# State space stage of a four-layer kernel: taps folded into the input weights, products in token-major form, outputs in channel-major form

**Trace summary.** How to read it: one execution, slowest core, us unless ns; L and a number is a source line. 1 busy time by engine, 2 the same in 40 slices (tenths; PEclk the granted TensorE clock), 3 DMA queues, 4 the chain that set the end, 5 groups by cost and what they waited for, 6 DMA issues and landing times.

```text
span 650.7 us, 11069 instructions; the slowest of 8 cores (638.5 to 650.7 us)
## 1 busy us (share of the span) xinstructions
PE 567.7 (87%) x4068; PEld 417.0 (64%) x4068; DVE 412.8 (63%) x775; ACT 384.2 (59%) x826; POOL 210.9 (32%) x253
## 2 busy tenths in 40 slices
PE   4789999999597979999999999999894259958997
PEld 3678888888434536777888888775451124636775
DVE  2587888989344546667777676556746855414565
ACT  4277787787624746776766565746564322126895
POOL 3344464656303320232322222421039225100123
PEclk9789999999987999999999999998997557556999
DMA  8300000000000000000000001045000000000000
GB/s 219 129 2 3 2 3 3 2 2 3 2 12 4 2 1 1 2 2 1 1 2 1 1 1 68 1 106 190 0 2 0 0 0 0 1 1 0 2 1 17
DMA packets 7021, 12.75 MB, mean 20 GB/s; under 512 B 3784, under 2 KB 5408, under 8 KB 6584
## 3 DMA queue, kind: packets, MB, share of 16 engines
q1 hardware_dynamic: 6968, 12.04, 6.2%
HBM read 11.52 MB, written 0.26 MB: 18 GB/s over the span
## 4 chain that ended last, share of the span: by engine, by line
PE 73%; DVE 11%; ACT 6%; issue 4%; POOL 2%; DMA 1%; PEldq 1%; PEld 1%; SPq 1%; DVEq 0%; POOLq 0%; ACTq 0%
PE ps L296 10%; PE ps L297 9%; PE ps L298 9%; PE ps L839 5%; PE ps L599 5%; PE ps L633 5%; PE ps L620 3%; PE ps L610 2%; PE ps L1036 2%; PE ps L1053 2%; PE ps L681 1%; PE ps L720 1%; POOL prob L1994 1%; DVE xc L1463 1%; PE ps L568 1%
## 5 line engine op out<-in xcount | busy, mean ns | idle before, releaser
L2027 POOL TENSOR_SCALAR prob<-prob,rsum 128x128 f32<-128x128 f32 (+3 forms) x64 | 47.8, 747 | 135.3 <-DVE rsum L1310 135.3
L292 DVE TENSOR_TENSOR pTl<-ps,pTh 128x512 fp32r<-128x512 f32 (+2 forms) x96 | 50.4, 553 | 48.1 <-ACT pTh L1786 47.9
L1623 ACT ACTIVATE od<-ps 32x256 f32<-32x256 f32 x128 | 48.0, 375 | 33.5 <-PE ps L633 32.3
L1786 ACT ACTIVATE pTh<-ps 128x512 fp32r<-128x512 f32 (+2 forms) x96 | 43.6, 490 | 26.4 <-PE ps L839 25.1
L1966 POOL TENSOR_TENSOR prob<-prob,sum 128x512 f32<-128x512 f32 x32 | 34.4, 1076 | 71.0 <-DVE sum L1151 71.0
L1777 ACT ACTIVATE prob<-ps,nmax 128x128 f32<-128x128 f32 (+3 forms) x64 | 47.6, 744 | 8.4 <-DVE nmax L1303 8.0
L1303 DVE TENSOR_REDUCE nmax<-ps 128x1 f32<-128x128 f32 (+3 forms) x64 | 48.0, 749 | 0.2 <-PE ps L829 0.2
L292 DVE TENSOR_TENSOR moe_hl<-moe_h,moe_hh 128x512 fp32r<-128x512 f32 x48 | 34.9, 728 | 20.2 <-ACT moe_hh L1848 18.5
L839 PE MATMUL ps<-ident,prob 128*128 128x128 f32 x288 | 43.2, 277 | 0.9 <-POOL prob L2027 0.8
L633 PE MATMUL ps<-probT,vw 64*128 64x128 f32 x512 | 38.1, 289 | 4.0 <-ACT vw L1614 3.9
L599 PEld LDWEIGHTS ps<-k,qm 64*64 64x64 f32 x1024 | 33.7, 139 | 11.5 <-issue 11.5
(11 more groups left out here) (309 smaller groups left out, 1505.3 us busy)
## 6 DMA issues: line engine op xcount, KB each, us to landing
moe_w<-in_moe_w SPq DMA_DIRECT2D x2, 2048.0 KB, 13.2
X<-in_x SPq DMA_DIRECT2D x4, 512.0 KB, 8.3
wqkvT<-in_wqkv SPq DMA_DIRECT2D x1, 1536.0 KB, 9.6
moe_w<-in_moe_w SPq DMA_DIRECT2D x2, 512.0 KB
wmaskf<-in_wmask SPq DMA_DIRECT2D x1, 768.0 KB, 6.8
wproj<-in_wproj SPq DMA_DIRECT2D x1, 512.0 KB, 9.8
phi_low<-pg SPq DMA_DIRECT2D x4, 64.0 KB, 1.9
out<-XO SPq DMA_DIRECT2D x1, 256.0 KB, 2.3
```

The costliest lines, as they stand in the source:

```text
L292: return eng.tensor_tensor(dst, whole, high.bitcast(F32), ALU.subtract)
L1623: ins = act.activation(od[r, n % 2, :, :, :].rearrange("p h s q -> p s h q"), own, ACT.Copy)
L2027: pool.tensor_scalar(pr, pr, rsum2[:, s % 4:s % 4 + 1], 1.0, ALU.mult, ALU.mult).then_inc(nm_done, 1)
```

**Timings so far.**

| what | value |
|---|---|
| time before, median of 3 runs | 654.43 us (652.43 to 655.04) |
| profiled execution, slowest core (core 1), first to last instruction | 650.7 us |
| span of the other cores | 638.5 to 650.2 us |
| TensorE busy | 567.7 us (87%) |
| VectorE / ScalarE / GpSimd busy | 412.8 / 384.2 / 210.9 us |
| mean granted TensorE clock, core 1 | 0.908 of full speed |

**Computes.**

```python
# D_MODEL 128, D_INNER 256, D_STATE 32, NHEADS 8, HEADDIM 32, D_CONV 4, CONV_DIM 320
xn = _rmsnorm(x, norm_w, jnp.finfo(x.dtype).eps)
zxbcdt = jnp.einsum('bld,ed->ble', xn, W_in)
z = zxbcdt[..., :D_INNER]
xBC = zxbcdt[..., D_INNER:D_INNER + CONV_DIM]
dt = zxbcdt[..., -NHEADS:]
xpad = jnp.pad(xBC, ((0, 0), (D_CONV - 1, 0), (0, 0)))
conv = sum((xpad[:, k:k + L, :] * conv_w[:, k] for k in range(D_CONV))) + conv_b
xBC = jax.nn.silu(conv)
xs = xBC[..., :D_INNER].reshape(Bsz, L, NHEADS, HEADDIM)
Bm = xBC[..., D_INNER:D_INNER + D_STATE]
Cm = xBC[..., D_INNER + D_STATE:]
dt = jax.nn.softplus(dt + dt_bias)
dA = jnp.exp(dt * -jnp.exp(A_log))
def step(state, inp):
    dA_t, dt_t, B_t, C_t, x_t = inp
    state = state * dA_t[:, :, None, None] + (dt_t[:, :, None] * x_t)[..., None] * B_t[:, None, None, :]
    y = jnp.einsum('bhpn,bn->bhp', state, C_t)
    return (state, y)
_, ys = jax.lax.scan(step, init, (tm(dA), tm(dt), tm(Bm), tm(Cm), tm(xs)))
y = jnp.moveaxis(ys, 0, 1) + Dp[None, None, :, None] * xs
y = y.reshape(Bsz, L, D_INNER)
y = _rmsnorm(y * jax.nn.silu(z), gnorm_w, 1e-05)
return x + jnp.einsum('ble,de->bld', y, W_out)
```

**Patch.** The taps are multiplied into the input weights on GpSimd during the first expert stage (`folded`), and the folded weights, the gate's weights and the bias are split into high and low parts there. TensorE then forms projection and taps at once, as 4 shifted products in three parts each, token-major for the blocks (no turning) and channel-major for B and C. The gate is projected channel-major. Cumulated decays, the state of the first four blocks (one accumulation), B-C products and the skip are formed for all blocks at once or accumulated in place; the diagonal products have their operands exchanged, so that the output is channel-major and is never turned. The mean square is a product with ones, applied after the outward product, in two halves. The outward weights are scaled by `gnorm_w` ahead of time. The norm ahead of the stage no longer ends a stage. Of the 8 experts of the last stage, 2 instead of 5 have the low parts of their weights made before it. The removed lines stand in the functions above; of the diff here are its added and unchanged lines, in the order TensorE, VectorE, ScalarE, GpSimd. Here `XBC` is 320, `LEAD` 3, `BEFORE5` 2, `BEFORE_A` 4, `HIGH_AT` 10.

```diff
...
+                a = small["a"]
+                def steps(i):
+                    pe.wait_ge(xr_done, i + 1)
                     for m in range(4):
...
+                        at = LEAD + m * P
+                        mm = pe.matmul(ps[:, 4, (4 * i + m) * NH:(4 * i + m + 1) * NH], xr[:, i, at:at + P], wdt[:], start=True, stop=True)
                     mm.then_inc(dt_mm, 1)
...
+                def conv(i):
+                    h, m = divmod(i, 4)
+                    pe.wait_ge(xrl_ready, h + 1)
+                    wait(pe, cv_out, i - 3)
+                    dst = ps[:, i % 4, 0:DI + DS]
+                    pe.matmul(dst, ones_r[:], cbias[:, 0:DI + DS], start=True, stop=False)
+                    for tap in range(TAPS):
+                        x, w = slice(m * P + tap, (m + 1) * P + tap), slice(tap * XBC, tap * XBC + DI + DS)
+                        mm = in_parts(pe, dst, xrh[:, h, x], xrl[:, h, x], taps_h[:, w], taps_l[:, w], start=False, stop=(tap == TAPS - 1))
+                    mm.then_inc(cv_mm, 1)
+                def conv_bc():
+                    for tap in range(TAPS):
+                        x, w = slice(tap, tap + HALF), slice(tap * XBC + DI, (tap + 1) * XBC)
+                        mm = in_parts(pe, ps[0:2 * DS, 7, :], taps_h[:, w], taps_l[:, w], xrh[:, 1, x], xrl[:, 1, x],
+                                      start=(tap == 0), stop=(tap == TAPS - 1))
+                    mm.then_inc(bc_mm, 1)
+                def project_z():
+                    pe.wait_ge(xo_left, 1)
                     for r in range(2):
...
+                        w = slice(Z_AT + r * P, Z_AT + (r + 1) * P)
+                        mm = in_parts(pe, ps[:, 5 + r, :], taps_h[:, w], taps_l[:, w], xrh[:, 1, LEAD:], xrl[:, 1, LEAD:])
+                    mm.then_inc(z_mm, 1)
+                def sums():
+                    pe.wait_ge(a_ready, 1)
+                    flat = a[:].rearrange("p c h -> p (c h)")
+                    pe.matmul(ps[:, 4, 64:128], after[:], flat, start=True, stop=False)
+                    for d in range(1, OWN0):
+                        pe.matmul(ps[:, 4, 64:64 + (OWN0 - d) * NH], ones[:], flat[:, d * NH:OWN0 * NH], start=False, stop=(d == OWN0 - 1))
+                    pe.matmul(ps[:, 4, 128:128 + OWN0 * NH], ones[:], flat[:, OWN0 * NH:], start=True, stop=True).then_inc(cum_mm, 1)
+                def entering():
+                    pe.wait_ge(sz_out, 1)
+                    pe.wait_ge(wide_ready, 1)
+                    for r in range(2):
+                        for j in range(OWN0):
+                            mm = pe.matmul(ps[:, 5 + r, j * P:(j + 1) * P],
+                                           a_wide[:, j, r * P:(r + 1) * P], upto[:], start=True, stop=True)
+                    mm.then_inc(ein_mm, 1)
+                def products():
+                    pe.wait_ge(bc_out, 2)
+                    for j in range(OWN0):
+                        mm = pe.matmul(ps[:, 7, j * P:(j + 1) * P], bcm[:, j * P:(j + 1) * P], ccm[:, j * P:(j + 1) * P], start=True, stop=True)
+                    mm.then_inc(gt_mm, 1)
+                def states(n):
+                    if n == 0:
+                        pe.wait_ge(dec_ready, 1)
+                    wait(pe, st_ready, n - 1)
+                    if n == 1:
+                        pe.wait_ge(gm_out, 1)
+                    blocks = range(OWN0) if n == 0 else (OWN0 + n - 1,)
+                    for i in blocks:
+                        pe.wait_ge(xw_ready, i + 1)
+                        mm = pe.matmul(ps[0:DS, 4 + 3 * (n % 2), 0:DI], xT[:, i, DI:DI + DS], xw[:, i, :],
+                                       start=(i == blocks[0]), stop=(i == blocks[-1]))
+                    mm.then_inc(ns_mm, 1)
+                def decays(j):
                     wait(pe, au_ready, j + 1)
...
+                    wait(pe, le_out, j - 1)
+                    if j == 0:
+                        pe.wait_ge(cv_out, CL)
                     for g in range(2):
...
+                        mm = pe.matmul(ps[:, 2 * (j % 2) + g, :], after[:], au[j][:, 4 * g:4 * g + 4, :].rearrange("p h t -> p (h t)"),
                                        start=True, stop=True)
                     mm.then_inc(ld_mm, 1)
+                def skips(j):
+                    pe.wait_ge(xd_ready, j + 1)
+                    if j == 0:
+                        pe.wait_ge(ein_out, 1)
+                    if j == 2:
+                        pe.wait_ge(le_out, 3)
+                    for r in range(2):
+                        pe.matmul(ps[:, (5, 0)[j // 2] + r, j * P:(j + 1) * P], xd[:, j, r * P:(r + 1) * P], ident[:], start=(j % 2 == 0), stop=False)
+                def inters(j):
+                    if j == 0:
+                        pe.wait_ge(gm_out, 1)
+                        pe.wait_ge(st_ready, OWN0)
+                    for r in range(2):
+                        mm = pe.matmul(ps[:, 4 + 3 * r, j * P:(j + 1) * P], st[:, j, r * P:(r + 1) * P], ccm[:, j * P:(j + 1) * P],
+                                       start=True, stop=True)
+                    mm.then_inc(yi_mm, 1)
+                def diagonals(j):
+                    pe.wait_ge(m_ready, j + 1)
+                    for r in range(2):
+                        for g in range(4):
+                            h = 4 * r + g
+                            mm = pe.matmul(ps[g * HD:(g + 1) * HD, (5, 0)[j // 2] + r, j * P:(j + 1) * P], xdt[:, j, h * HD:(h + 1) * HD],
+                                           mm2[:, j % 2, h, :], start=False, stop=(j % 2 == 1))
+                    mm.then_inc(yd_mm, 1)
+                def outward(n):
+                    x = slice(n * DI, (n + 1) * DI)
+                    if n == 0:
+                        pe.wait_ge(le_out, OWN0)
+                    pe.wait_ge(yg_out, n + 1)
+                    for r in range(2):
+                        mm = pe.matmul(ps[:, 2 + 3 * n, x], wout[:, r, :], yg[:, r, x], start=(r == 0), stop=(r == 1))
+                    mm.then_inc(wo_mm, 1)
+                    pe.wait_ge(ysq_done, n + 1)
+                    for r in range(2):
+                        mm = pe.matmul(ps[:, 3 + 3 * n, x], ones[:], ysq[:, r, x], start=(r == 0), stop=(r == 1))
+                    mm.then_inc(ss_mm, 1)
+                wait_loaded(pe, MAMBA)
+                steps(0)
+                steps(1)
+                pe.wait_ge(taps_ready, 4)
+                pe.wait_ge(ones_ready, 1)
+                for i in range(3):
+                    conv(i)
+                sums()
+                conv(3)
+                conv_bc()
+                project_z()
+                for i in range(4, CL):
+                    conv(i)
+                entering()
+                decays(0)
+                products()
+                states(0)
+                states(1)
+                decays(1)
+                states(2)
+                states(3)
+                skips(0)
+                skips(1)
+                decays(2)
+                for j in range(OWN0):
+                    inters(j)
+                diagonals(0)
+                decays(3)
+                diagonals(1)
+                skips(2)
+                skips(3)
+                diagonals(2)
+                outward(0)
+                diagonals(3)
+                outward(1)
...
             def stage5(k):
...
                 v = {n: t[:].rearrange("p c h -> p (c h)") for n, t in small.items()}
+                def heads(t):
+                    return t.rearrange("p (h d) -> p h d", d=HD)
+                def spread_h(t, n=P):
+                    return t.unsqueeze(2).broadcast_to([n, NH, HD])
+                for h in range(2):
+                    dve.wait_ge(xrh_ready, 2 * h + 1)
+                    low(dve, xrl[:, h, :], xr[:, h, :], xrh[:, h, :]).then_inc(xrl_ready, 1)
+                dve.wait_ge(dt_mm, 2)
+                dve.tensor_tensor(small["dtr"][:], ps[:, 4, 0:CL * NH].rearrange("p (c h) -> p c h", h=NH),
+                                  dtb[:].unsqueeze(1).broadcast_to([P, CL, NH]), ALU.add).then_inc(dt_out, 1)
                 dve.wait_ge(u_ready, 2)
                 link(dve.tensor_scalar(v["den"], v["u"], 2.0, None, ALU.add))
                 link(dve.reciprocal(v["den"], v["den"]))
...
                 link(dve.scalar_tensor_tensor(v["dt"], v["poly"], 2.0, v["pos"], ALU.mult, ALU.add))
                 dve.scalar_tensor_tensor(small["a"][:], small["dt"][:], -1.0,
                                          ea[:].unsqueeze(1).broadcast_to([P, CL, NH]), ALU.mult, ALU.mult).then_inc(a_ready, 1)
...
                 dve.wait_ge(dec_ready, 1)
...
+                link(dve.tensor_tensor(v["wst"], v["dec"], v["dt"], ALU.mult))
+                def weigh(i):
+                    dve.wait_ge(cv_out, i + 1)
+                    dve.tensor_tensor(heads(xw[:, i, :]), heads(xT[:, i, 0:DI]), spread_h(small["wst"][:, i, :]), ALU.mult).then_inc(xw_ready, 1)
+                def state(n):
```

(179 more changed lines are left out.)

311 lines of the change are left out of this document (59 added, 252 removed).

**Estimate beforehand.** The prediction took the 100.2 us state space stage as a chain of hand-overs with TensorE idling; 25 + 13 + 13 + 15 + 8 = 74 us gains 26, moved splits cost 2, a warmer clock returns 3: 654.4 - 27 = 627 us, between 612 and 642.

**Outcome.** Change in run time: -5.1%.

| | before | after |
|---|---|---|
| median time | 653.43 us (651.5 to 655.04) | 621.75 us (617.49 to 628.27) |
| ratio to before | | 0.9485, 95% interval 0.9424 to 0.9547 |
| span of the slowest core | 650.7 us | 615.7 us |
| span of the cores | 638.5 to 650.7 us | 612.4 to 615.7 us |
| mean granted clock, that core | 0.908 | 0.947 |

The kernel is about 5% faster. In some executions the cores of one die lag behind those of the other at a lower clock: medians here are over all executions, ratios leave those out, and in the two profiles where it happened (with fillers, and without GpSimd's split) only the die that does not lag is read. The page's core is now core 6. Its chain through the stage answers to the earlier trace rows; columns as there.

A forecast was written before the change was run, and what follows sets the result against it.

The forecast's parts named there:

- this stage at 74 us: State space stage, 100.2 us before: new products, decay and diagonal products, small ones and waits sum to 74, a gain of 26.
- The removed VectorE taps were on the path: State space stage: VectorE taps, begun only at 505.1 us after projection and softplus, are removed from the hand-over chain; no separate size.
- The added split products for taps and gate at 25 us: State space stage, TensorE: 122 added split products, most 288 columns wide, estimated at 25 us on the path.
- The softplus passes beside TensorE: State space stage: with fewer GpSimd weight splits, softplus steps should pass beside TensorE's work; no separate size.
- Decay and diagonal products at 26 us: State space stage, behind the split products: decay products stay at 13.3 us and diagonal products at 12.8 us.
- the exchange: Diagonal products: 128 columns and 32 weight columns instead of the reverse; 12.8 us kept for them.
- The small products at 15 us and the waits at 8 us: State space stage: entering decays, states, skips and outward products add about 15 us; waits on VectorE and ScalarE about 8.
- The work moved into the expert stages at 2 us: Two expert stages: the splits moved into them cost about 2 us.
- A warmer clock into the last stage, 3 us back: Last stage: a warmer clock on entering it gives some 3 us back.
- case of a clock that stays at half: State space stage: clock stays 0.50, split products 50 us, those behind 60, stage about 112, time 666; slower 0.04.
- case of full clock: State space stage all at full clock: decay and diagonal products some 16 us rather than 26, time about 614.

**Why the prediction was right in its time, and where its sum was not.**

The forecast was 627 us (612 to 642), a gain of 27 us; measured were 621.75 against 653.43 us, a gain of 31.7 us, inside the range. The main cause of the gain is that the state space stage lost the long chain of VectorE steps and hand-overs and got its work on TensorE back to back: it takes 54.8 instead of 100.3 us in the traces' slowest cores. The sum behind the forecast had this stage at 74 us, and its nearness to the measured time is in part luck.

**The removed VectorE taps were on the path: right, and the largest single part that was taken out by itself.** With taps 1 to 3 left out of the old kernel and nothing put in their place, it became 3.4% faster (ratio 0.9662, 0.9613 to 0.971), about 22 us; its stage went from 92 and 100.3 us (the old kernel's cores have these two levels, by their clock) to 78.5 us on most cores. Part of that is the taps' own 13 us, part is that no core stayed at the slow level. The way from 78.5 to 54.8 us was not taken apart in the same manner: what the turning of the blocks, the wait from block to block and the last turn and scale were worth each is argued from the chain, not shown.

**The added split products for taps and gate at 25 us: right, by 2.4 us too high.** These products, which form convolution, gate, B and C from high and low parts, take from 494.8 to 517.4 us with the decay sums among them, 22.6 us. The first 39, of 288 columns in fp32r (the format of the parts), take 5.3 us at full clock, 0.13 us each.

**The softplus passes beside TensorE: right.** Its instructions of 64 columns fell from 709 to 226 ns on average, as GpSimd's splits no longer ran beside them (before, they took 1.20 us each beside the splits and 0.24 us once these were over), and three blocks of products cover it: TensorE waits 1.5 us for it. With the sums, and so this wait, put ahead of all products the stage grew by 6.1 us to 60.8 us. The Trainium skill, "SBUF — State Buffer", section "Who interferes with whom", says that a VectorE instruction with two SBUF inputs contends with a GpSimd instruction that reads SBUF, that the ports which the two share are an exclusive lock, and that the order of issue decides who blocks. This case agrees where GpSimd's 4.42 us subtraction ran beside a VectorE subtraction, which started later, took 3.31 instead of 0.69 us and ended 0.5 us behind it.

**Decay and diagonal products at 26 us: the step that failed, on the side of too little gain.** They were carried over at their half-clock durations, 13.3 and 12.8 us. They take 7.8 + 2.6 = 10.4 us. Two things did it. The granted clock is 0.83 to 1.00 through the stage instead of 0.50 for most of it, which takes the decays from 13.3 to 7.8 us. And the exchanged operands let four products with 32 weight columns run side by side, each into its own quarter of the output rows: 16 records (half a product each) in 0.57 us, where the old form took 1.90 us at full clock. With the old form put back into the changed kernel they took 7.9 us and the stage grew by 6.3 us. That the narrow weights alone do not do it is seen in the state products of the same trace: they too have 32 weight columns, but all write the same output rows, and 10 records of 256 columns took 2.28 us, 0.11 us for each 128 columns, where the diagonal products took 0.57 / 16 = 0.04 us. The forecast named the exchange and gave it nothing; it had the full clock as a case of its own, with 16 us for the two. The Trainium skill, "TensorEngine Tiling (Array Packing)", section "Key Properties", says that different tiles of the array can load weights and multiply in parallel; the trace agrees, with 16 records of 273 ns each in 0.57 us.

**The small products at 15 us and the waits at 8 us: right.** From 517.4 us to the end of the stage, 31.3 us, TensorE was busy for 23.8 us, of which 10.4 are decay and diagonal products and 13.4 the others, and it waited for 7.4 us.

**Was it just the clock?** No, but a part of it was. With filler products in its waits the old kernel had a clock of 0.65 to 1.00 on three cores of one die and of 0.50 to 1.00 on the fourth, and its stage still took 88.7 to 96.1 us there; its time did not change (ratio 0.9996, 0.9952 to 1.0039), as in every execution at least one core stayed slow. The fillers held up the chain themselves, for 3.2 us and perhaps another 5.2 us. So, as far as the fillers could warm it, the clock alone is worth 11.6 to 20 of the 45.5 us, and at least 25 us need the new structure (estimates from these durations). In the changed kernel the clock is up where TensorE is busy for 8.5 to 10 of 10 us, from 490 to 530 us. That its being busy is what kept the clock up is argued: the old kernel also had 0.50 with TensorE busy for 10.0 of 10 us.

**The work moved into the expert stages at 2 us: wrong, 10 us in the first of them alone.** The first expert stage with the norm behind it took 59.7 instead of 49.7 us. GpSimd's subtraction on the taps holds up VectorE for 2.6 us, and then the granted clock is 0.50 from 470 to 480 us, where it was 1.00. With that subtraction left out, cores whose clock stayed at 1.00 took 53.2 and 53.4 us for this stretch and cores whose clock fell took up to 58.7; the time was the same (621.13 against 621.75 us). Five other VectorE subtractions of this stage are stretched beside GpSimd's other new work, by 4.0 us in all, which can be the rest. What lets the clock fall there is not settled.

**A warmer clock into the last stage, 3 us back: wrong, 0.7 us lost.** The part behind the stage took 67.0 instead of 66.3 us: TensorE was busy for 5.1 of 10 us in the tail of the stage, and from 550 to 560 us the clock was 0.50 although it was busy for 9.2 us. In the kernel with the sums ahead it was 0.83 there and that part took 64.0 us. So the 3 us are there to be had, and went with the clock. The 64.0 us are 0.9 us more than the 63.1 us of the old kernel's cores with the faster clock, which leaves little for the weight splits that were moved behind the stage.

Put together: the stage was forecast at 74 us and took 54.8. Of the 19 us, 15.7 are decay and diagonal products, 2.4 the split products and the rest the small ones and the waits. The moved work and the clock behind the stage, 2 us lost and 3 won by forecast, cost 10.7 us. In the spans of the slowest cores the gain was 35.0 us. The errors went opposite ways, and so the total was near: that part is luck.

Two of the forecast's side sums do not add up. Its case of a clock that stays at half has 50 us for the split products, 60 for those behind them and 8 of waits, which is 118 us and not 112, so about 672 us and not 666. Its case of full clock takes 10 us off the 627, which is 617 us and not 614. Neither is a term of the 627 us.

**What to carry to other kernels.**

A chain of short steps through several engines is worth rebuilding even when the new form does more multiplications: the idle engine had the time, and here the clock was higher where it was kept busy. When durations are carried from a stretch at half clock to one that will be dense, price them at full clock as well (four decay records took 3.71 us at half and 1.91 at full clock), and ask whether products with few weight columns can go side by side into separate quarters of the output. Filler work that is to raise the clock can end up on the path itself: read its own rows before the clock's worth is taken from such a run. Work moved to GpSimd must be priced at what it does to VectorE, whose instruction can wait for what is left of GpSimd's; and a gain of one stage must be followed into the next, where a shift of the clock took up to 3 us of it.

**What the runs showed of the hardware that was not expected.**

- The same kernel's cores had two levels of the state space stage, 92 and 100.3 us, by whether the clock was 0.84 to 0.90 between 544 and 554 us or 0.50 to 0.54, with TensorE busy for all of it in either case.
- Adding 6 us to the stage in the changed kernel, in two different ways, moved the time by no more than the intervals; behind the stage 3 us of the 6 came back in one of them (64.0 instead of 67.0 us) and 1.5 us in the other (65.5 us).
- Eight GpSimd subtractions of 232 columns took 6.4 us together where one of 1856 took 4.42 us, and stretched VectorE's subtractions to at most 1.15 us (core 1) instead of one to 3.31; the time shows no difference.
